# Second layer norm behind the feed-forward product, in an attention kernel on 16 images

## The edit

TensorE turns y itself instead of `yn`, and the product uses sign weights from which each output row's mean has been subtracted once at the start, so that the mean of y drops out of the product. The factor `rstd2` is applied where VectorE adds y: one fused operation for each of the two tiles in place of one addition over both. `yn`, `less2` and `shift2` are gone, and with them ScalarE's two activations and two of GpSimd's four small operations per image.

```diff
@@ GpSimd
             def scale_y(n):
                 pool.wait_ge(mv2_done, T * (n + 1))
-                need(pool, yn_done, T * n)
                 pool.tensor_scalar(var2[:, :], mv2[:, :, 1], EPS, None, ALU.add).then_inc(var2_done, 1)
-                pool.tensor_scalar(less2[:, :], mv2[:, :, 0], -1.0, None, ALU.mult).then_inc(less2_done, 1)
+                need(pool, z_done, n)
                 pool.wait_ge(var2_done, n + 1)
                 pool.tensor_tensor(rstd2[:, :], var2[:, :], power[:, :], ALU.pow).then_inc(rstd2_done, 1)
-                pool.wait_ge(rstd2_done, n + 1)
-                pool.wait_ge(less2_done, n + 1)
-                pool.tensor_tensor(shift2[:, :], less2[:, :], rstd2[:, :], ALU.mult).then_inc(shift2_done, 1)
@@ ScalarE
-            def normalize_y(n):
-                act.wait_ge(shift2_done, n + 1)
-                need(act, yt_done, n)
-                for t in range(T):
-                    nc.scalar.activation(yn[:, t, :], y[:, n % 2, t, :], ACT.Identity,
-                                         bias=shift2[:, t:t + 1], scale=rstd2[:, t:t + 1]).then_inc(yn_done, 1)
...
                 if live(i + 3):
                     both_edges(i + 3)
-                if live(i - 2):
-                    normalize_y(i - 2)
                 if live(i + 2):
                     first_part(i + 2)
@@ VectorE
                 nc.vector.scalar_tensor_tensor(signs[:, :, :], raw_w[:, :, :], 0.0, above[:, :, :],
                                                ALU.is_lt, ALU.subtract).then_inc(signed, 1)
+                dve.wait_ge(signed, 1)
+                nc.vector.tensor_reduce(sign_sum[:, :], signs[:, :, :], AX.X, ALU.add).then_inc(summed, 1)
+                dve.wait_ge(summed, 1)
+                nc.vector.tensor_scalar(sign_mean[:, :], sign_sum[:, :], 1.0 / D, None, ALU.mult
+                                        ).then_inc(averaged, 1)
+                dve.wait_ge(averaged, 1)
+                for t in range(T):
+                    nc.vector.tensor_scalar(centred[:, t, :], signs[:, t, :], sign_mean[:, t:t + 1], None,
+                                            ALU.subtract).then_inc(sign_centred, 1)
...
             def add_y(n):
                 dve.wait_ge(proj_done, n + 1)
-                need(dve, yn_done, T * (n - 1))
+                need(dve, yt_done, n - 1)
+                need(dve, z_done, n - 1)
...
-                need(dve, shift2_done, n)
+                need(dve, var2_done, n)
...
             def add_z(n):
                 dve.wait_ge(ffn_done, n + 1)
                 need(dve, z_out[n % 2], 16 * (n // 2))
-                nc.vector.tensor_tensor(z[:, n % 2, :, :], ps_z, y[:, n % 2, :, :], ALU.add).then_inc(z_done, 1)
+                dve.wait_ge(rstd2_done, n + 1)
+                for t in range(T):
+                    last = nc.vector.scalar_tensor_tensor(z[:, n % 2, t, :], ps_z[:, t, :], rstd2[:, t:t + 1],
+                                                          y[:, n % 2, t, :], ALU.mult, ALU.add)
+                last.then_inc(z_done, 1)
@@ TensorE
             def turn_y(n):
-                pe.wait_ge(yn_done, T * (n + 1))
+                pe.wait_ge(y_done, n + 1)
                 need(pe, o_turned, NG * upto(n + 1))
-                turn(ps_yt, yn, yt_done)
+                turn(ps_yt, y[:, n % 2, :, :], yt_done)
...
                 if i == 0:
-                    pe.wait_ge(signed, 1)
+                    pe.wait_ge(sign_centred, T)
                     pe.wait_ge(v_copied, 2)
-                    turn(ps_w, signs, turned)
+                    turn(ps_w, centred, turned)
```

More of the change, by code:

```diff
@@ L109, in build @@
         signs = sb("signs", [P, T, D])
+        sign_sum = sb("sign_sum", [P, T])
+        sign_mean = sb("sign_mean", [P, T])
+        centred = sb("centred", [P, T, D])
         x_sb = sb("x_sb", [P, 2, CH, T, D])
@@ L147, in build @@
         var2 = sb("var2", [P, T])
-        less2 = sb("less2", [P, T])
         rstd2 = sb("rstd2", [P, T])
-        shift2 = sb("shift2", [P, T])
-        yn = sb("yn", [P, T, D])
         yn_t = sb("yn_t", [P, T, S])
@@ L188, in build @@
         signed = sem("signed")
+        summed = sem("summed")
+        averaged = sem("averaged")
+        sign_centred = sem("sign_centred")
         turned = sem("turned")
@@ L252, in build @@
         var2_done = sem("var2_done")
-        less2_done = sem("less2_done")
         rstd2_done = sem("rstd2_done")
-        shift2_done = sem("shift2_done")
-        yn_done = sem("yn_done")
         yt_done = sem("yt_done")
```

## What the kernel has to compute

```python
h = (|conv(gray, scharr[0])| + |conv(gray, scharr[1])|) / 2      # gray: weighted sum of the 3 planes
h = h + attention(layernorm(h))      # 16 heads of 16, causal, low-rank projections, then @ W_o
h = h + layernorm(h) @ sign(weight).T
# layernorm(x) = (x - mean(x)) / sqrt(var(x) + 1e-5), over the last axis (256), no gain and no bias
```

## The kernel as it stood

| | before |
|---|---|
| time, median of 3 runs | 456.09 us |
| span of the profiled execution | 455.8 us |
| TensorE matmul busy | 377.0 us (83%) |
| VectorE busy | 260.6 us (57%) |
| ScalarE busy | 230.7 us (51%) |
| GpSimd busy | 165.7 us (36%) |
| chain that ended last: TensorE / DMA / ScalarE / VectorE / GpSimd | 57% / 16% / 5% / 6% / 3% |

### Its profile

How to read it: one execution, slowest core, us unless ns; L and a number is a source line. 1 busy time by engine, 2 the same in 40 slices (tenths; PEclk the granted TensorE clock), 3 DMA queues, 4 the chain that set the end, 5 groups by cost and what they waited for, 6 DMA issues and landing times.

```text
span 455.8 us, 9826 instructions
## 1 busy us (share of the span) xinstructions
PE 377.0 (83%) x3593; PEld 267.5 (59%) x3652; DVE 260.6 (57%) x491; ACT 230.7 (51%) x385; POOL 165.7 (36%) x345
## 2 busy tenths in 40 slices
PE   0047665779998999998999999999999998999954
PEld 0023343556666676766676667676767676776642
DVE  1522254446766676667676667676766566576430
ACT  1023432535574656565757465656565655455411
POOL 8422341304443343434353535353534342323110
PEclk9976659889999999999999999999999999999987
DMA  4986495968495959495949695866465525430000
GB/s 126 234 187 166 128 224 163 234 173 209 131 234 168 235 157 243 139 240 158 251 121 240 166 250 130 236 165 206 117 199 132 164 72 164 129 108 26 26 23 23
DMA packets 72184, 74.04 MB, mean 162 GB/s; under 512 B 6378, under 2 KB 65994, under 8 KB 72138
## 3 DMA queue, kind: packets, MB, share of 16 engines
q1 hardware_dynamic: 72138, 73.42, 60.9%
HBM read 51.97 MB, written 21.04 MB: 160 GB/s over the span
## 4 chain that ended last, share of the span: by engine, by line
PE 57%; DMA 16%; issue 7%; DVE 6%; ACT 5%; SPq 4%; POOL 3%; ACTq 0%; POOLq 0%; DVEq 0%
PE bank L806 11%; DMA q_st<-top_rows 8%; PE bank L930 7%; PE bank L817 7%; PE bank L893 4%; PE bank L866 4%; DMA qk_parts<-parts 4%; DVE rest L689 3%; PE bank L832 3%; SPq L310 3%; PE bank L851 3%; PE bank L933 2%; PE bank L799 2%; PE bank L910 2%; PE bank L868 2%
## 5 line engine op out<-in xcount | busy, mean ns | idle before, releaser
L696 DVE TENSOR_REDUCE top<-bank 128x4 f32<-128x1024 f32 x64 | 78.3, 1223 | 69.4 <-PE bank L868 69.4
L569 ACT ACTIVATE probs<-bank 128x1024 f32<-128x1024 f32 x64 | 65.4, 1022 | 28.0 <-PE bank L895 27.3
L817 PE MATMUL bank<-rows,band 102*32 102x256 f32 x512 | 35.7, 426 | 25.4 <-DMA rows<-gray_padded 22.5
L893 PE MATMUL bank<-q_st,k_st 99*128 99x256 bf16 x256 | 46.2, 274 | 10.9 <-DMA q_st<-top_rows 10.6
L866 PE MATMUL bank<-k_st,q_st 96*128 96x256 bf16 x256 | 47.7, 280 | 6.4 <-DMA k_st<-qk_parts 5.2
L689 DVE TENSOR_TENSOR rest<-bank,parts 128x512 f32<-128x512 f32 x32 | 20.6, 686 | 52.5 <-ACT parts L546 52.5
L930 PE MATMUL bank<-probs,v_ring 128*32 128x256 f32 x512 | 41.3, 394 | 9.2 <-DVE rest L689 2.8
L467 POOL TENSOR_TENSOR attn<-u,recip 128x256 f32<-128x256 f32 x32 | 19.8, 619 | 65.4 <-DVE recip L712 65.4
L523 ACT ACTIVATE edge<-bank 128x512 f32<-128x512 f32 x32 | 19.1, 597 | 46.6 <-PE bank L817 46.6
L817 PEld LDWEIGHTS bank<-rows,band 102*32 102x32 f32 x512 | 19.0, 120 | 38.2 <-issue 33.6
L701 DVE TENSOR_REDUCE top<-bank 128x4 f32<-128x512 f32 x64 | 41.2, 644 | 0.0
(11 more groups left out here) (89 smaller groups left out, 735.3 us busy)
## 6 DMA issues: line engine op xcount, KB each, us to landing
x_sb<-in_x SPq DMA_DIRECT2D x16, 768.0 KB, 6.8
rows<-gray_padded SPq DMA_DIRECT2D x48, 256.0 KB
qk_parts<-parts SPq DMA_DIRECT2D x16, 768.0 KB, 4.4
q_st<-qk_parts SPq DMA_DIRECT2D x96, 128.0 KB, 2.9
k_st<-qk_parts SPq DMA_DIRECT2D x96, 128.0 KB, 2.9
gray_padded<-gray SPq DMA_DIRECT2D x16, 258.0 KB, 3.5
out_dram<-z SPq DMA_DIRECT2D x16, 256.0 KB, 2.7
rows<-gray_padded SPq DMA_DIRECT2D x32, 24.0 KB
```

The source lines that it names most:

```text
L569: nc.scalar.activation(probs[:, g, :, 0:S], ps_k0, ACT.Exp, scale=SCALE).then_inc(exp0_done, 1)
L696: nc.vector.tensor_reduce(top[:, 1, g // 2, :, g % 2], ps_hi, AX.X, ALU.max, negate=True).then_inc(max_hi_done, 1)
L817: last = nc.tensor.matmul(ps_edge[b * RB:(b + 1) * RB, t, f, :], band[0:KC, f, :], rows[0:KC, n % 2, t * (P // RB) + b, :], start=True, st ...
L893: nc.tensor.matmul(ps_k0[:, i, :], k[:, hh, 0:P], q[:, hh, :], start=(i == b * two), stop=False, skip_group_check=True)
```

## Expected

TensorE was taken to set the pace in mid-run, and the last image's chain the end. The terms 2.3 + 3.7 + 0.5 - 0.2 + 1.0 - 0.3 = 7.0 us gave 449.1 us, range 446.2 to 452.6 us.

## Measured

The kernel now needs 1.5% less time.

The changed kernel takes 449.61 us, the median of 4 runs (447.87 to 451.36), beside 456.02 us (455.80 to 457.25) for the kernel before: 6.4 us less. The ratio of the two is 0.985, 95% interval 0.981 to 0.989. Medians and ranges in this document are over all runs; the ratios and their intervals leave out a run that lies over 1.5% above the fastest of its kernel, which is one run of 28 of the kernel before (459.66 us) and one of 10 of the kernel with the activations behind the casts (458.71 us).

The account below looks back on a forecast made before the run.

Parts of the forecast that it names:

- the chain of the last two images: At the end, where every engine waits for the last image's chain: the larger part of the gain, 5.0 of 7.0 us.
- The shorter chain: Last two images: turning no longer waits for statistics and activations, 3.7 us less on image 15, 0.5 us on image 14.
- The addition of z in two halves: Last two images: the sum over ps_z becomes two half-width operations, about 0.1 us more each, 0.2 us back.
- The clock on image 15's turning and product: Last image: with less TensorE idle time the clock may stay up, 1.8 us and some; half counted, 1.0 us.
- Mid-run: Middle images: without two activations ahead of the casts, most of TensorE's 2.8 us of waits go, about 2.3 us.
- The way to a slower end: Shifted transfers about double TensorE's 10.6 us of waits for row maxima, ending near 459 us; chance of slower 0.03.
- The start: Kernel start: centring adds four short VectorE operations, some 1.7 us, where VectorE has idle time; 0.3 us counted as loss.

## Looking back

### Why the prediction was right

**The main cause is the chain of the last two images.** With only images 14 and 15 changed the kernel took 449.86 us beside 454.88 us for the kernel before (ratio 0.9885, 0.985 to 0.992), and with all images changed but those two it took 454.77 us (ratio 1.001, 0.997 to 1.005). The prediction said 449.1 us and put the larger part, 5.0 of 7.0 us, there; measured was 449.61 us. From the start of image 14's y to the end of the last z it is 15.29 us in the changed kernel's profile, and 22.85 us before. That the forecast came within 0.5 us is in part luck: the clock gave 1.2 us more than was counted and mid-run, start and addition together gave less, and the median of the kernel before itself was 454.88, 456.02 and 457.72 us in three jobs.

**The shorter chain, said to be worth 3.7 us on image 15 and 0.5 us on image 14, since the turning no longer waits for statistics and activations.** Right. The turning of image 15's y starts 0.06 us behind y instead of 3.74 us, so 3.68 us less; image 14's starts 3.29 us behind y instead of 3.75 us, 0.46 us less, and as foretold it is held by the last value transpose, which needs the same bank.

**The addition of z in two halves, said to give back 0.2 us.** Mis-sized: a pair takes 0.88 us where the single addition took 0.69 us, so 0.4 us for the two images.

**The clock on image 15's turning and product, counted with half its worth, 1.0 us.** Right in mechanism, mis-sized. In the kernel before, the granted clock was 0.50 over these two. Once the idle time before the last turning falls from 4.46 us to 0.79 us, the clock stays at 2.4 GHz to the last product. That is worth 2.24 us on image 15: 0.45 us on the turning and 1.79 us on the product. With extra work on TensorE in that idle time and no wait removed, the kernel before took 452.52 us (ratio 0.996, 0.992 to 1.000), and the trace had the 2.24 us, at a granted clock of 1.00. The Trainium skill, "TensorE: Matmul & The Clock Gate", part 1, names two usual states of the array's clock, 1.2 and 2.4 GHz, set by how busy TensorE has been of late. The rows agree: in the same place the granted clock was 0.50 behind 4.46 us of idle time, and 1.00 behind 0.79 us of it and behind the added work. The prediction left out image 14, whose product also went from 3.52 us to 1.99 us in the profiles. This is not the change's to claim in full: in another kernel whose last two images were unchanged, the same product behind the same 1.11 us of idle time took 1.99 us. The same part of the Trainium skill's page says of the clock's rise at a kernel's start that its moment differs from run to run of one kernel. Whether the fall behind 1.11 us of idle time differs for the same reason, no run here shows. So the tail gives 6.0 us as a rule (3.68 + 0.46 - 0.4 + 2.24 = 5.98; 21.32 against 15.29 us between traces in which image 14 ran at full clock), and 7.6 us beside an execution like the profiled one before.

**Mid-run, said to give 2.3 us.** The mechanism is right: the ScalarE activations stood ahead of the cast of the query and key parts, and through VectorE's subtraction they held back the value product. An image without another wait now takes 22.65 us, not 22.98 us, and moving the activations behind the cast gave the same 22.65 us. The size was not: the prediction took the 2.8 us of waits for the most that could be won, but the profile puts only 0.26 us of wait on an image that became 0.34 us shorter, so that the whole is 3.5 us over eleven images. And the time shows little of it; there the prediction was too sure. From image 0's y to image 11's the profiles before and after are 1.9 us apart, as TensorE waited 2.9 us for transfers of row maxima in this stretch before and 4.8 us after. The way to a slower end that the prediction named was this kind of wait, about doubled over the run; it grew from 10.6 to 12.8 us. That the change causes the longer waits is not shown: in the three profiles at full load with the casts early they were 4.8, 4.0 and 3.7 us in this stretch, in the three with the casts late 2.9, 4.0 and 0.7 us. Moving the activations alone left the ratio at 0.999 (0.995 to 1.003). With most of the x load left out of both kernels these waits are gone from the stretch, and it is 3.5 us shorter (252.92 and 249.40 us). So the mid-run gain is real, about 3.5 us, but at full load it is smaller than the spread of the runs: the unchanged kernel ran between 451.56 and 458.18 us in 27 of 28 runs of one job.

**The start, counted with 0.3 us.** Open in size. The centring delays VectorE's next operation: it begins 6.64 us behind the start of the subtraction ahead of it in all four kernels with the centring, and 5.90 us in the four without, 0.74 us later. The delay is gone by the next subtraction, 13.69 to 14.25 us behind the first with the centring and 14.27 to 14.35 us without. Still image 0's y was 1.1 us later in the profile after. There TensorE waited 14.5 us for the transfers of row maxima and keys up to that point, and 12.2 us before. Why is not shown, and kernels with and without centring overlap in the time of image 0's y (120.1 to 121.4 us with it, 118.0 to 120.4 us without).

### What to carry to other kernels

- When a pipeline drains, what is slack in mid-run becomes the chain. Taking a step off one item's latency may pay only for the last items, but there it pays whole: here changing two images of 16 gave 5.2 us (3.5 to 6.9). Price the drain from its own timeline, apart from the steady stage.
- A wait on TensorE near the end can cost twice: the wait, and the products behind it at half clock (here 3.78 us instead of 1.99 us behind 4.46 us of idle time in all four profiles, and 3.5 us behind 1.11 us in two of four). A change that closes an idle stretch should be priced with both.
- If steps of a steady stage are uneven, look at the most frequent step before and after, not only at the total, and compare with a kernel whose load on the queue is cut. Take the account of waits by stage too: 14.5 of the 19.9 us of waits for row maxima and keys in the profile after lay before image 0's y, where they make no step uneven.

### What was unexpected

- The two centring operations have the same shape, but the first took 2.30 us and the second 0.34 us. The first began at 44.56 us, as GpSimd's subtraction for the third parts began (44.58 to 46.71), and ended some 0.15 us behind it:

```profile
44.56 2.56 DVE L656 TENSOR_SCALAR centred<-signs,sign_mean 128x256 f32<-128x256 f32 x2
```

```profile
44.58 2.13 POOL L439 TENSOR_TENSOR parts<-rest,parts 128x1024 bf16<-128x1024 f32 x1
```

  All four kernels with the centring show it (2.29 to 2.30 us). The Trainium skill, "SBUF — State Buffer", section "SBUF: two separate sides", says that a VectorE operation in a mode that uses two ports and a GpSimd operation need one shared pair of ports, which the first to start holds for its whole instruction while the other is fully blocked. The trace agrees that VectorE waited out the GpSimd operation, which took its usual 2.13 us. It does not show which was first to start: VectorE's is recorded 0.01 to 0.02 us earlier in all four. Nor does it show that this VectorE operation uses two ports. The wait cost VectorE's next operation 0.74 us: its data, from ScalarE, were there at 46.27 us, and it began at 47.04 us, right behind the centring.
- Cutting the x load to one sixth for images 2 to 15 made the kernel before some 9.5 us faster (446.41 us), although the packets had taken only 60.9% of the 16 DMA engines' time in the span. TensorE's waits for the row maxima fell from 10.6 us to 3.7 us between the two profiles, and the way to image 0's y became 5.65 us shorter.
